# A graph network's dense product over 2560 instead of 2176 columns, as two float32r products on exactly split rows

**Profiler page.** One profiled execution on the slowest core, in us unless ns is written; L12 is line 12 of the kernel. 1 busy time (PEld: TensorE's weight loads), 2 busy tenths in 40 slices (PEclk: granted clock), 3 DMA queues, 4 the chain that ended last, 5 costly groups with the idle time before them and its releaser, 6 DMA issues. The chain is left out here.

```text
span 3449.2 us, 44799 instructions
## 1 busy us (share of the span) xinstructions
PE 2895.1 (84%) x12853; PEld 1767.3 (51%) x12853; DVE 1543.7 (45%) x5381; ACT 1377.5 (40%) x3235; POOL 2530.2 (73%) x2655
## 2 busy tenths in 40 slices
PE   7678877777777777199999998999999888998984
PEld 5567655556655565044455553444555433445542
DVE  6399655555555555113333333232333423445445
ACT  5356655555555455033333332333333322222220
POOL 2677777777777777777777776777777767777775
PEclk9698998888888889699999999999999999999995
DMA  8798766666666664166666654666666556667763
GB/s 218 223 280 252 201 179 176 173 170 168 179 176 171 173 170 124 34 203 182 185 194 194 199 178 147 184 180 183 199 194 202 147 173 191 198 197 221 208 187 108
DMA packets 491898, 631.26 MB, mean 183 GB/s; under 512 B 163477, under 2 KB 402096, under 8 KB 491648
## 3 DMA queue, kind: packets, MB, share of 16 engines
q0 software_dynamic: 122192, 324.68, 34.1%
q1 hardware_dynamic: 340848, 277.92, 27.0%
q10 hardware_dynamic: 28608, 25.71, 2.3%
HBM read 558.00 MB, written 70.05 MB: 182 GB/s over the span
## 5 line engine op out<-in xcount | busy, mean ns | idle before, releaser
L1218 POOL DMA_INDIRECT ring<-message_table,src_index x1545 | 1469.4, 951 | 498.5 <-issue 480.9
L1269 PE MATMUL ps<-ring,attention_work 128*128 128x384 f32 (+1 forms) x2940 | 1146.1, 537 | 79.9 <-DMA attention_work<-message_table 69.7
L604 POOL DMA_INDIRECT ring<-attention_table,src_index x784 | 765.9, 977 | 244.9 <-issue 244.3
L1269 PEld LDWEIGHTS ps<-ring,attention_work 128*128 128x128 f32 x2940 | 550.7, 192 | 546.1 <-issue 281.8
L1824 PE MATMUL ps<-ring,one_hot 128*128 128x265 f32 x1568 | 525.8, 453 | 22.3 <-issue 21.0
L1590 ACT ACTIVATE ring<-one_hot 128x384 f32<-128x384 uint8 (+1 forms) x735 | 362.1, 553 | 191.2 <-PE ps L1269 131.1
L1824 PEld LDWEIGHTS ps<-ring,one_hot 128*128 128x128 f32 x1568 | 310.1, 218 | 88.9 <-issue 55.0
L1343 PE MATMUL ps<-ring,attention_work 128*32 128x256 f32 x3090 | 255.8, 401 | 107.8 <-DMA ring<-message_table,src_index 107.6
L613 POOL DMA_INDIRECT dense_adjacency<-times,cell x277 | 269.4, 972 | 84.4 <-issue 84.4
L1444 DVE SCALAR_TENSOR_TENSOR block_o<-ps,inv_deg,root 128x256 f32<-128x256 f32 x147 | 71.1, 484 | 546.4 <-PE ps L1307 546.4
L1793 PE MATMUL ps<-ring,ident 128*128 128x224 f32 x224 | 93.4, 508 | 259.3 <-DMA ring<-attention_table,src_index 259.3
(11 more groups left out here) (185 smaller groups left out, 3514.7 us busy)
## 6 DMA issues: line engine op xcount, KB each, us to landing
attention_work<-message_table SPq DMA_DIRECT2D x360, 256.0 KB, 3.3
attention_work<-in_dst_edges SPq DMA_DIRECT2D x112, 448.0 KB
ring<-message_table,src_index POOLq DMA_INDIRECT x1545
one_hot<-dense_adjacency SPq DMA_DIRECT2D x63, 336.0 KB, 3.9
one_hot<-dense_adjacency SPq DMA_DIRECT2D x42, 448.0 KB, 4.4
attention_sums<-sums_out SPq DMA_DIRECT2D x112, 132.5 KB
dense_adjacency<-root SPq DMA_DIRECT2D x14, 952.0 KB, 7.9
ring<-attention_table,src_index POOLq DMA_INDIRECT x784
```

Of the source, the lines that this page charges most:

```text
L604: pool.indirect_dma_start(m.ring[:, k, t, 0:cols], None, table, bass.IndirectOffsetOnAxis(ap=m.src[:, at:at + 1], axis=0)).then_inc(s[f"ro ...
L1218: pool.indirect_dma_start(m.quad_ring[:, k, j, :], None, m.tables[w.l], bass.IndirectOffsetOnAxis(ap=m.src[:, t:t + 1], axis=0)).then_inc( ...
L1269: last = nc.tensor.matmul(m.ps[:, 2 + half, 0:cols], m.m_rows[:, u % HELD_ROWS, half * P:(half + 1) * P], m.a_rows[:, k, 0:cols], start=(j ...
```

**Timings so far.**

| | before |
|---|---|
| time, median of 3 runs | 4130.63 us (4130.44 to 4150.11) |
| span of the profiled execution, first to last instruction | 3449.2 us |
| mean granted TensorE clock | 0.916 |
| busy TensorE / weight load | 2895.1 us (84%) / 1767.3 us (51%) |
| busy VectorE / ScalarE | 1543.7 us (45%) / 1377.5 us (40%) |
| busy GpSimd | 2530.2 us (73%) |

**Reference program.**

```python
def sage_conv(x, src, dst, pW, pb, lW, lb, rW):
    msg = relu(x @ pW + pb)[src]
    agg = segment_sum(msg, dst, num_segments=N)
    deg = segment_sum(ones((src.shape[0],)), dst, num_segments=N)
    mean = agg / maximum(deg, 1.0)[:, None]
    out = mean @ lW + lb + x @ rW
    return out / maximum(norm(out, axis=-1, keepdims=True), 1e-12)

h = silu(sage_conv(x, src, dst, pW0, pb0, lW0, lb0, rW0))
h = silu(sage_conv(h, src, dst, pW1, pb1, lW1, lb1, rW1))
h = sage_conv(h, src, dst, pW2, pb2, lW2, lb2, rW2)
out = x + layernorm(h) * ln_w + ln_b
```

**Modification.**

- The dense part takes 2560 columns (five passes of 512) and the gathered part starts at tile 315, not 267. The table of counts has more cells to scatter: 325 columns of 128 cells, before 277.
- Message rows are split by VectorE, a pair of blocks at a time, into `high` (rounded to float32r) and `low` (the float32 rest, stored as float32r). Each dense step is two float32r products for each half, where it was one float32 product.
- The counts are cast to float32r, in seven buffers, before six.
- Rows are loaded in pairs that no longer cross a sweep; the 245th step of a sweep loads one block alone. Before, a pair joined the last block of one sweep and the first of the next and read both from the earlier sweep's table.
- A chunk may finish two blocks of nodes, and the places of the blocks, of the splits and of the casts follow from that. Two pairs of semaphores are joined.

```diff
--- before.py
+++ after.py
@@ -28,6 +28,7 @@
 from itertools import count
 
 fp32 = mybir.dt.float32
+fp32r = mybir.dt.float32r
 int32 = mybir.dt.int32
 uint8 = mybir.dt.uint8
 ALU = mybir.AluOpType
@@ -59,7 +60,7 @@
 assert BLOCKS == GROUP * GROUPS and CHUNKS == SUPER * SUPERS and SUPERS == GROUPS
 HW = HD + 1
 WIDE = HEADS * HW
-PASS_COLS = [512, 512, 384, 384, 384]
+PASS_COLS = [512, 512, 512, 512, 512]
 PASSES = len(PASS_COLS)
 PASS_AT = [sum(PASS_COLS[:part]) for part in range(PASSES)]
 DENSE, HALF = sum(PASS_COLS), max(PASS_COLS)
@@ -87,8 +88,8 @@
 RUN_PART = 8
 RUN_PARTS = RUN // RUN_PART
 COUNT_FROM = 1
-COUNT_ROOT = 32
-ZEROS = 476
+COUNT_ROOT = 31
+ZEROS = 448
 ZERO_STORES = 14
 LINE = CHUNKS * TILES
 REAL = E - (P - 1) * LINE
@@ -96,7 +97,9 @@
 SPAN = OWN + 2 * RUN
 SWEEP = OWN + RUN
 NOWHERE = float(1 << 24)
-STREAM = 6
+STREAM = 7
+SPLITS = 6
+SPLIT_PAIRS = SPLITS // 2
 BUNCH = 7
 BUNCHES = 2
 HELD_ROWS = 8
@@ -1048,7 +1051,9 @@
 
 STEPS = PASSES * BLOCKS
 DENSE_EARLY = 6
-DENSE_LAST = 56
+ROWS = STEPS + STEPS % 2
+DENSE_LAST = 51
+assert STEPS % BUNCH == 0 and BLOCKS * P * DENSE + P * OWN < 1 << 24
 
 
 def chunk_tiles(q):
@@ -1091,18 +1096,28 @@
 
 
 
-    taken = {min(q for q in range(WORK) if window_base(q) >= (n + 1) * P): n for n in range(DENSE_BLOCKS, BLOCKS - 1)}
+    slots = [[] for _ in range(WORK)]
+    for n in range(DENSE_BLOCKS, BLOCKS - 1):
+        slots[min(q for q in range(WORK) if window_base(q) >= (n + 1) * P)].append(n)
+    ready = [min(q for q in range(WORK) if steps_done(q) >= (part + 1) * BLOCKS) for part in range(PASSES)]
     for part in range(PASSES):
-        q = min(q for q in range(WORK) if steps_done(q) >= (part + 1) * BLOCKS) + 2
+        last = ready[part + 1] if part + 1 < PASSES else WORK - 1
         for n in range(PASS_AT[part] // P, (PASS_AT[part] + PASS_COLS[part]) // P):
-            while q in taken:
-                q += 1
-            taken[q] = n
-    assert len(taken) == BLOCKS - 1 and max(taken) < WORK
-    return taken, [taken[q] for q in sorted(taken)] + [BLOCKS - 1]
+            q = min(range(ready[part] + 2, last + 1), key=lambda q: (len(slots[q]), q))
+            slots[q].append(n)
+    assert max(map(len, slots)) <= 2
+    return slots, [n for taken in slots for n in taken] + [BLOCKS - 1]
 
 
 TAKEN, ORDER = node_slots()
+assert sorted(ORDER) == list(range(BLOCKS))
+
+
+def combine_after(q, k):
+
+    before, slots = steps_done(q - 1) if q else DENSE_EARLY, len(TAKEN[q])
+    wanted = before + ((steps_done(q) - before) * (2 * k + 1) + slots) // (2 * slots)
+    return min(wanted, (before // BLOCKS + 1) * BLOCKS)
 
 
 class Sweep:
@@ -1112,17 +1127,14 @@
         self.chunk0 = l * WORK
         self.slot0 = l * BLOCKS
         self.step0 = l * STEPS
+        self.row0 = l * ROWS
         self.pass0 = l * PASSES
 
     def block(self, i):
         return ORDER[i]
 
-    def slot_at(self, q):
-        return ORDER.index(TAKEN[q]) if q in TAKEN else None
-
-    def slots_before(self, q):
-
-        return sum(p < q for p in TAKEN)
+    def slots_at(self, q):
+        return [ORDER.index(n) for n in TAKEN[q]]
 
     def there(self, i):
         return 0 <= i < BLOCKS
@@ -1170,21 +1182,41 @@
 def pair_runs(x):
 
 
-    first, second = 2 * x % STEPS % BLOCKS, (2 * x + 1) % STEPS % BLOCKS
+    d = 2 * x % ROWS
+    first, second = d % BLOCKS, (d + 1) % BLOCKS
+    if d + 1 == STEPS:
+        return [(0, first, 1)]
     return [(0, first, 2)] if second else [(0, first, 1), (1, second, 1)]
 
 
+def rows_of(x):
+
+    return sum(rows for _, _, rows in pair_runs(x))
+
+
+def step_of_row(v):
+
+
+    l, d = divmod(v, ROWS)
+    return l * STEPS + min(d, STEPS - 1)
+
+
 def pair_landed(x):
 
     return 16 * sum(len(pair_runs(y)) for y in range(x % HELD_PAIRS, x + 1, HELD_PAIRS))
+
+
+def second_of(x):
+
+    return 2 * x + 2
 
 
 LAYERED = dict(
     rows0=None, rows1=None, rows2=None, rows3=None, rows4=None, rows5=None, rows6=None, rows7=None, rows8=None, rows9=None,
     placed=0, places=None, onehot=0, summed=2, kept=2, flipped=2, merged=1, small0=None, small1=None, pair0=None,
-    pair1=None, pair2=None, pair3=None, cast=0, streamed=0, turned=1, lmm=1, o=1, norm2=0, floor=0, newton=0, inv_norm=0, h=1,
-    htrans=1, ht=1, proj=1, evac=1, relu=0, put0=None, put1=None, stats=0, mv=0, square=0, length=0, shift=0, kept0=None,
-    kept1=None, biased=0, scaled=0, out=1, own=0, saved0=None, saved1=None)
+    pair1=None, pair2=None, pair3=None, cast=0, split=0, streamed=0, turned=1, lmm=1, o=1, norm2=0, floor=0, newton=0, inv_norm=0, h=1,
+    htrans=1, ht=1, proj=1, evac=1, relu=0, put0=None, put1=None, stats=0, mv=0, square=0, shift=0, kept0=None,
+    kept1=None, scaled=0, out=1, own=0, saved0=None, saved1=None)
 
 
 def layers(nc, m, a, block, s, stored):
@@ -1237,13 +1269,14 @@
             u = w.step0 + d
             if u % BUNCH == BUNCH // 2:
                 bunch(u // BUNCH + 1)
-            if u % 2:
+            if d % 2:
                 return
-            if u >= HELD_ROWS:
-                sp.wait_ge(s["streamed"].sem, s["streamed"].done(u + 1 - HELD_ROWS))
-            for at, j, rows in pair_runs(u // 2):
-                sp.dma_start(m.m_rows[:, (u + at) % HELD_ROWS:(u + at) % HELD_ROWS + rows, :],
-                             m.tables[w.l][j * P:(j + rows) * P].rearrange("(j p) d -> p j d", p=P)).then_inc(s[f"pair{u // 2 % HELD_PAIRS}"], 16)
+            v = w.row0 + d
+            if v >= HELD_ROWS:
+                sp.wait_ge(s["split"].sem, second_of((v - HELD_ROWS) // 2))
+            for at, j, rows in pair_runs(v // 2):
+                sp.dma_start(m.m_rows[:, (v + at) % HELD_ROWS:(v + at) % HELD_ROWS + rows, :],
+                             m.tables[w.l][j * P:(j + rows) * P].rearrange("(j p) d -> p j d", p=P)).then_inc(s[f"pair{v // 2 % HELD_PAIRS}"], 16)
 
         sp.wait_ge(stored["put"], 16 * BLOCKS)
         sp.dma_start(m.dst_at, m.at_dram).then_inc(s["places"], 16)
@@ -1260,14 +1293,15 @@
     def _(pe):
         def sweep_step(w, d):
             u = w.step0 + d
-            k, j, cols = u % STREAM, d % BLOCKS, PASS_COLS[d // BLOCKS]
-            pe.wait_ge(s[f"pair{u // 2 % HELD_PAIRS}"], pair_landed(u // 2))
+            v, k, j, cols = w.row0 + d, u % STREAM, d % BLOCKS, PASS_COLS[d // BLOCKS]
+            pe.wait_ge(s["split"].sem, second_of(v // 2))
             pe.wait_ge(s["cast"].sem, s["cast"].done(u))
             if j == 0:
                 pe.wait_ge(s["turned"].sem, s["turned"].free(w.pass0 + d // BLOCKS))
             for half in range(2):
-                last = nc.tensor.matmul(m.ps[:, 2 + half, 0:cols], m.m_rows[:, u % HELD_ROWS, half * P:(half + 1) * P], m.a_rows[:, k, 0:cols],
-                                        start=(j == 0), stop=(j == BLOCKS - 1))
+                for part, rows in enumerate((m.high, m.low)):
+                    last = nc.tensor.matmul(m.ps[:, 2 + half, 0:cols], rows[:, v % SPLITS, half * P:(half + 1) * P], m.a_rows[:, k, 0:cols],
+                                            start=(j == 0 and part == 0), stop=(j == BLOCKS - 1 and part == 1))
             last.then_inc(s["streamed"].sem, 1)
 
         def flip(w, q):
@@ -1333,7 +1367,7 @@
                 done += 1
 
             def chunk(q):
-                u, i = w.chunk0 + q, w.slot_at(q)
+                u = w.chunk0 + q
 
                 def sums(r):
                     v = u * DEPTH + r
@@ -1352,13 +1386,16 @@
                         done += 1
 
                 def node():
-                    if i is not None:
+                    for k, i in enumerate(w.slots_at(q)):
                         turn(w, i - 1)
-                        dense((done + steps_done(q) + 1) // 2)
+                        dense(combine_after(q, k))
                         combine(w, i, q)
+                        if k + 1 < len(TAKEN[q]):
+                            dense((combine_after(q, k) + combine_after(q, k + 1)) // 2)
+                        else:
+                            dense(steps_done(q))
+                        project(w, i - 1)
                     dense(steps_done(q))
-                    if i is not None:
-                        project(w, i - 1)
 
                 if q == WORK - 1:
                     flip(w, q - 1)
@@ -1460,38 +1497,56 @@
             norm_statistics(nc, dve, m, s, m.b_o[:], i)
             dve.wait_ge(s["mv"].sem, s["mv"].done(i))
             nc.vector.scalar_tensor_tensor(m.b_degree[:], mean, mean, var, ALU.mult, ALU.add).then_inc(s["square"].sem, 1)
-            dve.wait_ge(s["square"].sem, s["square"].done(i))
-            nc.vector.tensor_scalar(m.b_degree[:], m.b_degree[:], float(D), NORM_EPS * NORM_EPS, ALU.mult, ALU.max).then_inc(s["length"].sem, 1)
-            dve.wait_ge(s["length"].sem, s["length"].done(i))
+            dve.wait_ge(s["square"].sem, second_of(i) - 1)
```

(42 more changed lines are left out.)

**Estimate beforehand.** GpSimd's queue of gathers and scatters was taken to bound attention and sweeps, with TensorE also full in the sweeps. Gathers -183, scatters +62 and allowances +25 summed to -96 us, giving 4035 us, range 3990 to 4100.

**After the run.** Run time went down by 2.8%.

The changed kernel takes 4017.7 us (median of 4 runs, 4013.89 to 4038.98) against 4136.44 us (4130.44 to 4150.11) before: a ratio of 0.972, 95% interval 0.9696 to 0.9744. It is about 2.8% or 119 us faster.

The account below looks back on a forecast made before the run.

Parts of the forecast that it names:

- 144 gathers fewer at 1.27 us, -183 us; 48 scatters more, +62 us: GpSimd's queue: 48 gathers fewer in each sweep save 183 us; 48 more cell scatters ahead of the sweeps cost 62 us.
- GpSimd gathers with hardly a wait for anything else: Three sweeps: GpSimd is full, issuing 1541 gathers at 1.27 us each, with hardly a wait.
- TensorE is full at 97%; its saving is not added: Three sweeps: TensorE, 97% busy, stops bounding as dense work falls from 382 to 225 us a sweep; no gain added.
- A float32r pass costs a quarter: Dense product on TensorE: with float32r passes at a quarter, two over 2560 columns take about 225 us a sweep.
- the rival, half: Dense product: a float32r pass at half that speed takes 449 us a sweep, total about 4390 us; slower given 0.11.
- The prediction's 1.79 ns a column: Dense product on TensorE: the float32 product costs 1.79 ns a column in all its passes, 1146 us over three sweeps.
- +20 us for slower gathers, +5 us for later starts: Sweeps: allowance of 20 us for gathers slowed beside added VectorE work, and 5 us for later starts of the sweeps.
- 2 x 0.57 expected: VectorE's splits in the sweeps: copy and subtract at 0.57 us each per 512 columns, together 140 us a sweep.

**Why the prediction held, and where its steps missed.**

The prediction said 4035 us (3990 to 4100), from 4130.6 us; 4017.7 us was measured, 119 us or 2.8% faster, interval of the ratio 0.9696 to 0.9744.

**Main cause.** The change takes 48 gathers out of each sweep and adds 48 scatters before the sweeps, all on GpSimd's one queue, and the time of both stages follows the count of these transfers. The three sweeps became 191 us shorter (753.1, 753.5 and 752.0 us to 692.6, 686.4 and 688.2), 1.33 us for each of the 144 gathers; the last scatter starts 64 us later (1689.2 to 1753.2 us), 1.33 us for each of the 48. With one gather of eight and its one-hot product left out of the changed kernel, and nothing taken from its dense work or its number of chunks, the time fell by 229 us, 1.34 us for each of 171. That the three prices are so nearly equal is partly luck. Sweep by sweep a gather was worth 1.26 to 1.40 us in the change, and 1.08 to 1.46 us when one of eight was left out; and over the six profiles of 3790 to 4137 us the last scatter starts at 1689 us with 277 scatters and at 1747 to 1754 us with 325, so 1.2 to 1.4 us each.

**"144 gathers fewer at 1.27 us, -183 us; 48 scatters more, +62 us".** Right in what the time follows and nearly in size: -191 and +64 us. A gather was worth 1.33 us, more than the 1.25 us from one start to the next, because GpSimd also pauses between chunks and the pauses went down with the number of gathers. Why they do is not shown.

**"GpSimd gathers with hardly a wait for anything else".** This step failed. It held only in the profile that was read, which spanned 3449.2 us (the short profile) where the timed runs took 4130; the prediction took the 681 us as standing outside of what it reasoned on. Profiled again, the kernel before spans 4137.2 us, and GpSimd pauses before 50 of the 65 chunks of the first sweep, 1.7 us in the median: some 104 us a sweep beyond the regular step, and sweeps of 753 for 645 us. The forecast survived by luck. Nothing in it priced the pauses, and they stayed nearly as they were, 102, 96 and 92 us in the three sweeps of the changed kernel. What a change to the pauses themselves would bring could not have been priced from that profile.

**"TensorE is full at 97%; its saving is not added".** The conclusion, no gain of its own, was right, and the premise was not. Even in the short profile the third sweep had TensorE busy only 84% at a granted clock of 0.92. In the repeated profile the first sweep has it busy 88% (659 of 753 us). With the split products alone, at 2176 columns, its busy time in that sweep fell from 659 to 541 us and the kernel took 4133.4 us beside 4137.9 (interval of the ratio 0.9976 to 1.0009): the dense work was not what bound it. But a TensorE bound was near: with 2560 columns and the float32 product, the first two sweeps took 729 us for the 690 of the changed kernel, TensorE was 92% busy, and only 36 of the 120 us came. The float32r products are worth nothing alone and some 84 us (4101.4 against 4017.7) once the dense part is wider.

**"A float32r pass costs a quarter; the rival, half".** It came near the quarter. In the changed kernel, at a granted clock of 1.00, the products start 0.23 us apart, each with 512 columns:

```profile
2005.16 0.39 PE L1303 MATMUL ps<-count_rows,high_rows 128*128 128x512 f32 x1
2005.39 0.40 PE L1303 MATMUL ps<-count_rows,low_rows 128*128 128x512 f32 x1
2005.62 0.39 PE L1303 MATMUL ps<-count_rows,high_rows 128*128 128x512 f32 x1
```

That is 0.46 us for the pair. The float32 product of 512 columns, at a granted clock of 1.00 in the repeated profile of the kernel before, takes 0.86 us from start to start (four of them, two records each, from 2029.26 to 2032.69 us). So one float32r product costs 0.27 of a float32 product, and two cost 0.54 of it, not the half. The prediction's 1.79 ns a column was worked out from busy time; from start to start it is 1.68 ns. An estimate by these starts, 490 pairs at 0.46 us, gives 225 us of dense work a sweep, as predicted. The Trainium skill, page "FP8 and Floating Point Precision", section "Matmul Precision", says that true float32 is made of four passes through the array and that the reduced form reads a shortened float32; the trace has 3.7 between the two products where four passes for one would give 4.

**"+20 us for slower gathers, +5 us for later starts".** This term of the sum was mis-sized. VectorE's two operations were priced well in sum (0.437 + 0.700 us, with 2 x 0.57 expected). The regular step from gather to gather did grow, from 1.259 to 1.274 us in the first sweep when only the splits were added, which would be 23 us over 1545 gathers; but the pauses shrank by as much (105.6 to 96.4 us in that sweep), and the whole kernel did not move. Whether the pauses absorbed the slower step, or shrank because TensorE had less to do, was not separated. At 2560 columns the step is 1.269 us with the splits and 1.255 us without. The Trainium skill, page "GPSIMD Engine Reference", section "Specifications", says that GpSimd shares its interface to the on-chip memory with VectorE and lists VectorE instructions with two inputs there as contending; the subtract is one, and the slower step agrees, though the time shows nothing of it. The places between the sweeps and the end grew by 7 us in all. So +7 in place of +25 us, and the sum -120 in place of -96 us.

**What stays open.** Why GpSimd pauses. It has slots for five chunks of gathered rows, and at the start of a chunk it waits until TensorE has read the chunk five before. In the short profile TensorE reads a chunk's rows 5 us in the median after the last of them was gathered (27 us at most); in the repeated profile it is 41 us and in the changed kernel 42 us, so there the slots are mostly full, and at most chunks GpSimd goes on only when some are freed. The transfers are not what is late: by the records of the DMA packets, the last packet of a gather ends 2.6 to 2.9 us after the gather's start, in the median of each sweep, in the short profile and in all the others. TensorE's dense work alone is not it either: with its busy time cut by 18% in the first sweep (the split products alone) the rows still wait 39 us. No run separated the rest of its chain, or a late delivery of its signals, from a limit in GpSimd's queue; so it stays open too why a gather left out brings its 1.3 us when GpSimd stands waiting for slots. What made one execution 681 us shorter was not found either.

**What to carry to other kernels.**

Set the profiled span beside the timed median first; where they differ by a sixth, take one more profile before pricing anything that rests on waits. Price a change by the count of the instructions that set the pace, and find out which these are by leaving some of them out; take the saving of a second engine as room that lets the first saving come through, not as a term of its own: here one half of the change was worth 0, the other 36 us, both together 120. Where an engine also waits, a slower step may leave the time as it is: here a step slower by 0.015 us went with pauses shorter by 9 us a sweep, and the time did not move.

**What the runs showed of the hardware that was not expected.**

In the repeated profile of 4137 us, an engine that waits for TensorE often starts long after the product it waits for ends in the records. ScalarE's copy of the one-hot sums (line 1511), first in the profile of 3449 us (the short profile), TensorE's product and then ScalarE:

```profile
1714.84 0.64 PE L1343 MATMUL ps<-ring,attention_work 128*32 128x256 f32 x8
1715.55 0.38 ACT L1511 ACTIVATE ring<-ps 128x256 f32<-128x256 f32 x1 [1.17 <-PE ps L1343]
```

and in the repeated profile of the same kernel:

```profile
2035.76 0.64 PE L1343 MATMUL ps<-ring,attention_work 128*32 128x256 f32 x8
2040.19 0.38 ACT L1511 ACTIVATE ring<-ps 128x256 f32<-128x256 f32 x1 [5.06 <-remote]
```

The copy starts 0.07 us after the product's end (1715.48) in one and 3.79 us after it (2036.40) in the other. Over all copies whose engine stood idle, the median is 0.067 us in the short profile, 3.8 us in the repeated one and 4.6 us in the changed kernel, but 0.19 us with 2560 columns and the float32 product, where TensorE is 92% busy in two of the three sweeps. So not every long execution has the delay to the same degree. Signals that come late and ends that are recorded early would look the same.

GpSimd's gathers and pauses together keep one rate wherever TensorE is not near full: in the median a chunk of 8 gathers takes 11.7 us in the kernel before, profiled again, with the splits alone and in the changed kernel, and a chunk of 7 takes 10.3 us. That is 1.46 to 1.48 us a gather, whether TensorE is busy 88% of the first sweep or 72%. In the first two sweeps with the float32 product on 2560 columns it is 12.2 us.
